# A graph network of four layers: six of 32 gather columns by TensorE, flat scans and one-hots per column

### Which function is being tuned?

```python
src, dst = sorted by dst                        # 212500 edges
x = layernorm(x + segment_sum(x[src], dst) @ W0)                          # edge stage 0
# edge stage 1: attention, 4 heads, then a GRU
feat = (x @ W_gat).reshape(N, 4, 32)
e = leaky_relu(el[src] + er[dst], 0.2)
ee = exp(e - segment_max(e, dst)[dst])
alpha = ee / segment_sum(ee, dst)[dst]
agg = segment_sum(feat[src] * alpha[:, :, None], dst)
x = layernorm(x + elu(gru(agg, x)))
# edge stage 2: both degrees are histograms of src and dst
x = layernorm(x + segment_sum((x * out_deg ** -.5)[src], dst) * in_deg ** -.5 @ W2 + b2)
# edge stage 3: a radial network on every edge, and a tensor product
x = layernorm(x + self_part(x) + segment_sum(tensor_product(x[src], sh, radial(edge)), dst) / 4)
```

### What was edited?

Edge stages 0, 1 and 2 take six columns of each chunk from TensorE (before: none, none and four). Columns are given to PSUM banks in turn, where before each had its own; a bank can serve several columns of a chunk. In the attention stage the message arrays are turned so that the 32 columns are innermost, one scan covers all 32 features of a head (ScalarE writes its factors, widened over the features, into PSUM), and ScalarE turns the result into the layout of the store. In edge stage 0 the one-hots are made column by column, each compared with one number per partition, from a bf16 ramp in SBUF. The host's key arrays follow KP. The declarations and the loads and stores that follow from this are cut below.

```diff
-KP = 4
-K0 = 0
-K2 = 4
+KP = 6
+K0 = 6
+K1 = 6
+K2 = 6
...
+    def bank(self, b, c):
+        return (b * self.k + c) % len(self.banks), (b * self.k + c) // len(self.banks)
...
     def product(self, pe, i, b, c):
 
+        at, turn = self.bank(b, c)
         if c == 0:
             pe.wait_ge(self.s.picks_made[b], i + 1)
-        pe.wait_ge(self.s.used[c], i * 2 + (b + 1))
+        pe.wait_ge(self.s.used[at], i * self.per_pair + (turn + 1))
         pe.nop(nofuse=True)
-        out = self.g.ps[:, self.banks[c], 0:self.width * TW]
+        out = self.g.ps[:, self.banks[at], 0:self.width * TW]
         for t in range(TG):
             for n in range(3):
                 last = self.nc.tensor.matmul(out, self.picks[:, b, t, c * P:(c + 1) * P],
                                              self.parts[:, t, n].rearrange("p f j -> p (f j)"),
                                              start=(t == 0 and n == 0), stop=(t == TG - 1 and n == 2))
-        last.then_inc(self.s.made[c], 1)
+        last.then_inc(self.s.made[at], 1)
...
     def take(self, dve, i, b, c):
 
-        dve.wait_ge(self.s.made[c], i * 2 + (b + 1))
-        ps = self.g.ps[:, self.banks[c], 0:self.width * TW].rearrange("p (f j) -> p f j", j=TW)
+        at, turn = self.bank(b, c)
+        dve.wait_ge(self.s.made[at], i * self.per_pair + (turn + 1))
+        ps = self.g.ps[:, self.banks[at], 0:self.width * TW].rearrange("p (f j) -> p f j", j=TW)
         self.nc.vector.tensor_tensor(self.masked[:, c], ps, bcast(self.mask[:, c, :], 1, self.width), ALU.mult)\
-            .then_inc(self.s.used[c], 1)
+            .then_inc(self.s.used[at], 1)
...
                 if column is not None:
-                    column(i, b, m)
+                    for c in range(m * K2 // RSTEPS, (m + 1) * K2 // RSTEPS):
+                        column(i, b, c)
...
                         if first:
+                            cols = bass.ds(i * (2 * J) + b * J, J)
+                            nc.vector.tensor_copy(high[:, :, :], hi[:, :, cols])
+                            nc.vector.tensor_copy(low[:, :, :], lo[:, :, cols])
+                            dve.drain()
                             for q in range(J // OH):
                                 h = q % 2
-                                if k:
-                                    col.take(dve, i, b, q)
+                                mine = range(q * k // (J // OH), (q + 1) * k // (J // OH))
+                                for c in mine:
+                                    col.take(dve, i, b, c)
                                 dve.wait_ge(oh_used[h], i * (J // OH) + (b * (J // OH) + q) // 2 + 1)
-                                cols = bass.ds(i * (2 * J) + (b * J + q * OH), OH)
+                                dve.nop(nofuse=True)
                                 for e in range(2):
-                                    nc.vector.tensor_tensor(
-                                        onehot_hi[:, h, e], bcast(iota_ps[:, 0:NP_], 1, OH),
-                                        bcast(hi[:, e, cols], 2, NP_), ALU.is_equal)
-                                    last = nc.vector.tensor_tensor(
-                                        onehot_lo[:, h, e], bcast(iota_ps[:, 0:NC_], 1, OH),
-                                        bcast(lo[:, e, cols], 2, NC_), ALU.is_equal)
+                                    for c in range(OH):
+                                        at = q * OH + c
+                                        nc.vector.tensor_scalar(onehot_hi[:, h, e, c, :], iota_b[:, :], high[:, e, at:at + 1], None, ALU.is_equal)
+                                        nc.vector.tensor_scalar(onehot_lo[:, h, e, c, :], iota_b[:, 0:NC_], low[:, e, at:at + 1], None,
+                                                                ALU.is_equal)
                                 dve.drain().then_inc(oh_made[h], 1)
-                                if k:
-                                    col.put(buf[:, b, J - k + q, :], q)
+                                for c in mine:
+                                    col.put(buf[:, b, J - k + c, :], c)
...
+        col = Columns(nc, g, sb, "e1", g.table1, k, D + H, (5, 6, 7))
...
+        wexp = g.ps[:, 0, 0:J * H].rearrange("p (h j) -> p h j", h=H)
+        rowexp = g.ps[:, 0, J * H:2 * J * H].rearrange("p (h j) -> p h j", h=H)
+        wide = [g.ps[:, 1 + 2 * n:3 + 2 * n, :].rearrange("p a (f j) -> p (a f) j", j=J) for n in range(2)]
...
-                        for j in range(J):
+                        for j in range(J - k):
...
+            @block.tensor
+            def _(pe):
+                col.free_at_first(pe)
+                pe.wait_ge(col.s.table_made, 1)
+                with pe.Fori(0, PAIRS) as i:
+                    for b in range(2):
+                        for c in range(k):
+                            col.product(pe, i, b, c)
...
                         act.wait_ge(expo_ready, i * 2 + (b + 1))
-                        nc.scalar.activation(wexp[:, :, :], expo[:, 0], ACT.Exp)
+                        nc.scalar.activation(wexp, expo[:, 0], ACT.Exp)
                         nc.scalar.activation(rowexp, expo[:, 1], ACT.Exp).then_inc(wexp_ready, 1)
+                        for h in range(H):
+                            act.wait_ge(wide_used[h % 2], i * 4 + (b * 2 + h // 2 + 1))
+                            nc.scalar.activation(wide[h % 2][:, :, 1:J], bcast(expo[:, 0, h, 1:J], 1, D), ACT.Exp)\
+                                .then_inc(wide_made[h % 2], 1)
+                        act.wait_ge(s.buf_free[b], 16 * i + 16)
                         act.wait_ge(s.scanned[b], i + 1)
+                        nc.scalar.activation(acc[:, b, :, 0:H], top[:, b].rearrange("p h j -> p j h"), ACT.Copy)
+                        nc.scalar.activation(acc[:, b, :, H:2 * H], den[:, b].rearrange("p h j -> p j h"), ACT.Copy)
+                        nc.scalar.activation(acc[:, b, :, 2 * H:ROW1], msg[:, b].rearrange("p h f j -> p j (h f)"), ACT.Copy)\
+                            .then_inc(turned[b], 1)
+                        act.wait_ge(turned[b], i + 2)
                         act.dma_start(rows_v[:, chunk_cols(i, b, ROW1)], acc[:, b].rearrange("p j f -> p (j f)"))\
                            .then_inc(s.buf_free[b], 16)
 
...
+                        col.make_mask(dve, i, b)
                         dve.drain()
-                        v.tensor_copy(er_carry[:, :], er[:, J - 1, :])
-                        dve.wait_ge(s.rows_in[b], (16 * J) * i + 16 * J)
-                        v.tensor_tensor(e2[:, :, :], gat[:, b, :, D:D + H], er[:, :, :], ALU.add)
+                        v.tensor_copy(er_carry[:, :], er[:, :, J - 1])
+                        for c in range(k):
+                            col.take(dve, i, b, c)
+                            if c:
+                                col.put(gat[:, b, J - k + c - 1, 0:D + H], c - 1)
+                            dve.drain()
+                        col.put(gat[:, b, J - 1, 0:D + H], k - 1)
+                        dve.drain()
+                        dve.wait_ge(s.rows_in[b], (16 * (J - k)) * i + 16 * (J - k))
+                        v.tensor_tensor(e2[:, :, :], gat[:, b, :, D:D + H].rearrange("p j h -> p h j"), er[:, :, :], ALU.add)
                         dve.drain()
                         v.scalar_tensor_tensor(e[:, :, :], e2[:, :, :], 0.2, e2[:, :, :], ALU.mult, ALU.max)
                         dve.drain()
-                        dve.wait_ge(s.buf_free[b], 16 * i + 16)
+                        dve.wait_ge(turned[b], i + 1)
                         for h in range(H):
-                            v.tensor_tensor_scan(acc[:, b, :, h], neg[:, :], e[:, :, h], g.carry[:, h:h + 1], ALU.add, ALU.max)
+                            v.tensor_tensor_scan(top[:, b, h, :], neg[:, :], e[:, h, :], top[:, 1 - b, h, J - 1:J], ALU.add, ALU.max)
                         dve.drain()
-                        v.tensor_tensor(expo[:, 1], e[:, :, :], acc[:, b, :, 0:H], ALU.subtract)
-                        v.tensor_tensor(e2[:, 0:1, :], bcast(neg[:, 0:1], 2, H), g.carry[:, 0:H].unsqueeze(1), ALU.add)
-                        v.tensor_tensor(e2[:, 1:J, :], bcast(neg[:, 1:J], 2, H), acc[:, b, 0:J - 1, 0:H], ALU.add)
+                        v.tensor_tensor(expo[:, 1], e[:, :, :], top[:, b], ALU.subtract)
+                        v.tensor_tensor(e2[:, :, 0:1], bcast(neg[:, 0:1], 1, H), top[:, 1 - b, :, J - 1:J], ALU.add)
+                        v.tensor_tensor(e2[:, :, 1:J], bcast(neg[:, 1:J], 1, H), top[:, b, :, 0:J - 1], ALU.add)
                         dve.drain()
-                        v.tensor_tensor(expo[:, 0], e2[:, :, :], acc[:, b, :, 0:H], ALU.subtract)
+                        v.tensor_tensor(expo[:, 0], e2[:, :, :], top[:, b], ALU.subtract)
                         dve.drain().then_inc(expo_ready, 1)
+                        col.make_picks(dve, i + b, 1 - b)
                         dve.wait_ge(wexp_ready, i * 2 + (b + 1))
```

(83 more changed lines are left out.)

21 lines of the change are left out of this document (13 added, 8 removed).

### What does the profiler show before the change?

The page is one execution under the profiler, slowest core; times in us unless marked ns, Lnnn a source line. Parts: engine busy times, 40 slices in busy tenths (PEclk is TensorE's granted clock), DMA queues, the critical chain, the costliest instruction groups (busy, mean ns, idle before and its releaser), DMA issues. The chain is left out here.

```text
span 9192.6 us, 66844 instructions
## 1 busy us (share of the span) xinstructions
PE 3461.1 (38%) x14562; PEld 2398.8 (26%) x14562; DVE 5657.2 (62%) x14979; ACT 1349.6 (15%) x4344; POOL 6799.5 (74%) x6969
## 2 busy tenths in 40 slices
PE   1111111112000000000048777777536666666663
PEld 1111111111000000000045444444325454554542
DVE  6555555553387887878744333333348787887874
ACT  0000000000000000000032111111123433434331
POOL 7777777776777777777567777777677777777775
PEclk9999999999999999999969888888755555555555
DMA  1111111111122222222223232323222222222221
GB/s 53 25 27 27 27 25 27 27 27 34 31 67 76 74 68 76 67 76 74 68 67 74 61 69 61 69 61 69 56 42 53 49 55 49 51 53 49 55 49 30
DMA packets 337625, 482.68 MB, mean 53 GB/s; under 512 B 155383, under 2 KB 297469, under 8 KB 319965
## 3 DMA queue, kind: packets, MB, share of 16 engines
q0 software_dynamic: 222624, 125.25, 9.4%
q10 hardware_dynamic: 32760, 214.49, 7.2%
q1 hardware_dynamic: 82210, 142.64, 5.6%
HBM read 215.90 MB, written 265.97 MB: 52 GB/s over the span
## 5 line engine op out<-in xcount | busy, mean ns | idle before, releaser
L1548 POOL DMA_INDIRECT e_gat<-x,idx x1664 | 1705.6, 1025 | 522.9 <-issue 506.8
L1084 POOL DMA_INDIRECT e_gat<-table,idx x1664 | 1625.7, 977 | 520.6 <-issue 506.8
L317 POOL DMA_INDIRECT e_rows<-in_x,idx x1664 | 1585.5, 953 | 508.2 <-issue 508.2
L317 POOL DMA_INDIRECT e_rows<-table,idx x1456 | 1391.0, 955 | 519.7 <-issue 471.6
L1585 PE MATMUL ps<-w3p,e_h 65*128 65x256 f32 x3328 | 1457.9, 639 | 789.0 <-DVEq L1660 746.9
L339 DVE TENSOR_TENSOR_SCAN e_rows<-cont,carry,e_rows 128x32 f32<-128x32 f32 x3328 | 619.9, 264 | 1831.0 <-DMA e_rows<-table,idx 1019.2
L1585 PEld LDWEIGHTS ps<-w3p,e_h 65*128 65x128 f32 x3328 | 1095.3, 334 | 1151.1 <-DVEq L1660 826.3
L1155 DVE TENSOR_TENSOR_SCAN e_acc<-e_wexp,carry,e_acc 128x32 f32<-128x32 f32 x6864 | 1286.4, 271 | 6.1
L287 PE MATMUL ps<-e_col_parts,e_col_picks 125*128 125x320 bf16 x6240 | 984.4, 321 | 369.5 <-DVE e_col_masked L300 369.5
L666 PE MATMUL ps<-e_onehot_lo,e_onehot_hi 128*125 128x100 bf16 x3328 | 398.1, 307 | 1660.0 <-DVEq L613 1660.0
L1197 PE MATMUL ps<-ident,b_wide 128*128 128x128 f32 x3 | 0.9, 439 | 2306.8 <-DVEq L1219 2306.8
(11 more groups left out here) (274 smaller groups left out, 3320.7 us busy)
## 6 DMA issues: line engine op xcount, KB each, us to landing
rows<-e_acc ACTq DMA_DIRECT2D x52, 2176.0 KB, 7.1
rows<-e_rows SPq DMA_DIRECT2D x104, 512.0 KB, 2.7
hidden<-e_h ACTq DMA_DIRECT2D x104, 512.0 KB, 5.2
e_h<-hidden SPq DMA_DIRECT2D x52, 1024.0 KB, 7.7
e_rows<-in_x,idx POOLq DMA_INDIRECT x1664
e_gat<-table,idx POOLq DMA_INDIRECT x1664
e_gat<-x,idx POOLq DMA_INDIRECT x1664
rows<-e_out ACTq DMA_DIRECT2D x52, 512.0 KB, 2.7
```

Of the source, the lines that this page charges most:

```text
L317: pool.indirect_dma_start(buf[:, b, j, :], None, table, bass.IndirectOffsetOnAxis(g.idx[:, b, j:j + 1], 0)).then_inc(s.rows_in[b], 16)
L1084: pool.indirect_dma_start(gat[:, b, j, :], None, g.table1[:, :], bass.IndirectOffsetOnAxis(g.idx[:, b, j:j + 1], 0)).then_inc(s.rows_in[b] ...
L1548: pool.indirect_dma_start(gat[:, b, j, :], None, g.x3[:, :], bass.IndirectOffsetOnAxis(g.idx[:, b, j:j + 1], 0)).then_inc(s.rows_in[b], 16)
```

### What were the times without the change?

| quantity | value |
| --- | --- |
| time, median of 3 | 9201.08 us (9196.39 to 9202.5) |
| time of the profiled execution | 9194.37 us |
| its span | 9192.6 us |
| GpSimd busy | 6799.5 us (74%) |
| VectorE busy | 5657.2 us (62%) |
| TensorE products busy | 3461.1 us (38%) |
| ScalarE busy | 1349.6 us (15%) |

### What was predicted before the run?

GpSimd's gathers were taken to set the pace in all three stages, with other chains taking over after the change. The sum was 9201 - 125 - 50 + 50, less some for a higher clock: 9060 us, range 8800 to 9330 us.

### What happened to the run time?

New time over old: 1.0428, so slower.

The kernel after the change took 9592.38 us (median; 9588.66 to 9597.39) against 9199.08 us beside it: the ratio is 1.0428, 95% interval 1.041 to 1.0446, so it is slower by 393 us. The prediction was 9060 us with a range of 8800 to 9330.

A forecast was written before the change was run, and what follows sets the result against it.

The forecast's parts named there:

- the 930 us of gathers taken out: All three edge stages: ceiling from fewer gathers, 52 x (7.7 + 7.7 + 2.5) = 930 us, little of it expected.
- the attention stage at 40 us a chunk, a gain of 50 us: Stage 1: VectorE gets shorter, but next picks follow the last column and maxima; 40 us a chunk, saving 50 us.
- 4.5 + 18 + 13.5 + 4 us: Stage 1 chunk: picks 4.5, first three banks until first take 18, three more columns 13.5, then 4 us.
- edge stage 0 at 38.6 us, a gain of 125 us: Stage 0: columns 24.3 us, then histogram alternating with one-hots about 14.3 us; 38.6 us a chunk, saving 125 us.
- The 0.135 us: TensorE's columns: one product estimated at 0.135 us at a granted clock of 0.98, 30 products a column.
- its strongest other way: Stages 0 and 1: clock 0.86 or below, chunks 42 to 43 us; stage 2 39 us; about 9450 us; slower 0.31.
- edge stage 2, a loss of 50 us unless the clock rises: Stage 2: two more columns add 9.5 us of TensorE; 36.5 us a chunk against 35.5, costing 50 us unless clock rises.

The follow-up runs named there:

- e4_consecutive_reads: Kernel after the change, with stage 1's message products reading 1024 consecutive values and stage 2 at four columns, not six: 9296.23 us, ratio to before 1.0106.
- e2_more_buffers: Kernel after the change, with four one-hot buffers, not two, in stage 0; four PSUM banks, not three, and exponentials in SBUF in stage 1: 9161.24 us.

### Why was the prediction wrong?

**The main cause.** A column is the rows of 128 edges, gathered by one indirect DMA or made by 30 products of TensorE. Moving six columns to TensorE in stages 0 and 1 put them into a loop in which VectorE and TensorE wait for each other, and that loop is longer than the 32 gathers were. With indirect DMA for all columns of those two stages, and all other parts of the change kept, the kernel took 9158.7 us; with the columns 9592.4 us. The 434 us are the columns' cost, and the rest of the change gained 40 us. Between the traces before and after, 204 us of the loss are in the attention stage (stage 1), 62 us in stage 0, and 128 us ahead of the first chunks of the three stages. An estimated 200 us of the loss in the two stages go with TensorE's clock, which was 0.50 behind its pauses of 4.6 to 8.2 us (worked out below).

**Right: that the gathers set the pace before, and that little of the 930 us of gathers taken out would come.** GpSimd went from being the limit to being idle for 39% and 47% of stages 0 and 1. But little became less than nothing.

**Wrong, the largest term: the attention stage at 40 us a chunk, a gain of 50 us.** It took 45.7 us (on a base of 41.7): a loss of 204 us. The loop was named rightly: VectorE's picks (its comparisons, which TensorE multiplies by), three columns ahead, three columns behind the first take (VectorE's masking of a finished column, which frees its PSUM bank), maxima, picks again. Its terms were mis-sized: 4.5 + 18 + 13.5 + 4 us were put, and 3.4 + 20.8 + 16.6 + 4.6 us measured. From picks to first take was put at 18 us and took 20.8, since each of the four message products took 2.13 us and not 1.21: the turned arrays make VectorE read the gathered rows in steps of 40 values. With 1024 consecutive values read in their place (the messages are then other numbers) the product took 1.21 us again, the stretch 17.1 us and the chunk 40.1 us. From one product's start to the next it is 2.05 us for 1024 elements after the change (2.0 ns each) against 1.13 us with the consecutive reads (1.1 ns each). The take of the sixth column came 16.6 us after the first where 13.5 were put: 2.1 us of this is column four, whose products ran slowly behind TensorE's pause, and most of the rest is the takes themselves. That three columns stand inside VectorE's loop is shown by one more PSUM bank: 39.4 us a chunk and 10.0 us from first to sixth take. Making the picks earlier, outside the tail, gave 3.2 us, their own length.

**Wrong: edge stage 0 at 38.6 us, a gain of 125 us.** It took 41.0 us. The chain was the right one (columns, then one-hots and histogram in turns of 4.6 and 1.9 us). Its columns were put at 24.3 us, 180 products at 0.135 us, and took 26.2: five columns ran at 0.136 us a product, the first at 0.195. The 0.135 us was an estimate; in stage 2 before the change the products start 0.136 us apart at a granted clock of 1.00 and 0.267 us apart at 0.50 (medians of 5300 to 6500 us), and the 0.158 us at 0.86 lies between them. The histogram and waits took 14.8 us and not 14.3. The base was off too: before the change the stage took 39.8 us and not 41, since its gathers come 1.25 us apart and the 1.29 of the attention stage was used. Four columns in place of six gave 37.3 us, and doubled one-hot buffers 39.1 us, where VectorE, busy for 35.7 us of a chunk, is likely next.

**Wrong in its cause, and left out of the sum: the clock.** The forecast gave stages 0 and 1 a high clock, because they have no f32 products, and its sum had no slow column; its strongest other way was a fall to 0.86 as TensorE gets busier, with chunks of 42 to 43 us there and 9450 us in all. No run shows that f32 products lower the clock: stage 2 has some 320 of them in 700 us before the change and after it, and its clock was 0.86 before and 0.97 after. In stages 0 and 1 the granted clock was 0.83 and 0.85, but not from load: with TensorE busy for 0.96 of stage 2 it rose from 0.86 to 0.97, with four columns and so less load in stage 0 (TensorE busy for 0.65 of the time and not 0.78) it fell to 0.76, and with 40 products of zeros put into each of two pauses of stage 0 (busy for 0.90) it rose to 0.92 and the chunk fell from 41.0 to 39.7 us. In all three the clock was higher where TensorE was busier. The fine windows of stage 1 after the change show it inside one chunk (length, busy time and instructions of PE, PEld, DVE, ACT and POOL, granted clock, DMA share, GB/s):

```profile
3282.00:3286.00 4.00, 2.92 (x20) 1.66 (x17) 0.97 (x2) 0.00 (x0) 3.08 (x4) 1.00 0.20 26
3286.00:3290.00 4.00, 0.00 (x0) 0.00 (x0) 3.42 (x13) 0.68 (x3) 3.08 (x4) 0.97 0.12 16
3290.00:3294.00 4.00, 0.87 (x4) 0.45 (x5) 3.81 (x12) 1.64 (x2) 0.34 (x1) 0.50 0.04 5
3294.00:3298.00 4.00, 4.00 (x19) 2.23 (x18) 4.00 (x3) 0.00 (x0) 0.00 (x0) 0.67 0.00 0
3298.00:3302.00 4.00, 4.00 (x29) 2.55 (x27) 3.88 (x3) 0.00 (x0) 0.00 (x0) 1.00 0.00 0
```

TensorE stops at about 3285 us, the clock goes from 1.00 to 0.50 in the pause, and the first products behind it run at half speed: 0.300 us from start to start at 0.50, where it is 0.153 us at 1.00 (medians of 3200 to 3900 us). All 80 pauses of 4.8 us and more from 2700 to 4500 us end at a clock of 0.50. The clock is a large part of the loss. In stage 0 the slow column costs 1.8 us of a chunk, and 1.2 us came back with the pauses filled (the whole kernel was 53 us shorter). In the attention stage column four took 0.222 us a product behind a pause of 5.6 us (median); with the pause cut to 1.5 us by the consecutive reads, or to 0.8 us by the fourth bank, it took 0.152 us, and in both runs some 2 us a chunk more came back than the edit itself explains. Worked out from these steps, 52 x (1.8 + 2.1) = 200 us is an estimate of what the slow columns cost in the two stages. By this estimate the chunks would take some 39.2 and 43.6 us without them, still more than the 38.6 and 40 us of the forecast. Filling the pauses of the attention stage was not tried.

**Half right: edge stage 2, a loss of 50 us unless the clock rises.** It rose, and the stage took 35.05 us a chunk against 35.11: two columns fewer for GpSimd and two more for TensorE are worth nothing. With four columns the gathers set 35.1 us; with six it is most likely TensorE, busy for 0.96 of the time.

**Left out: the start of each stage.** The table has to be loaded and split into three parts before the first column. The first chunk of stage 0 ended 58 us later, and the gap ahead of the attention stage grew by 54 us. With the columns taken out of these two stages, the two times were 81 and 295 us against 76 and 294 before, so some 106 of the 112 us belong to the columns. The gap ahead of stage 2 grew by 16 us, but 11 of these were still there without those columns; their cause is open.

### What carries over to other kernels?

When work is moved from the engine that sets the pace to two others, add up the loop that these two form (who waits for whose buffer, and how many are ahead), with the durations in the new layout: here three PSUM banks put three columns, 16 us, inside VectorE's loop, and a fourth took 6.3 us of it out, the column itself and the 2 us that it lost to the clock. Count what every stage pays once, such as preparing a table. And read TensorE's clock as a sign of pauses: here the loop of stage 1 stopped it for 8.2 and 5.8 us in a chunk and paid again behind each stop, in a column whose products started 0.22 us apart and not 0.153.

### What did the runs show of the hardware?

The granted clock in the profile's windows is 1.00 in stage 0 before the change, but the histogram's products are slow there. The trace's records of the clock begin at 4623 us. The group of 1000 to 1700 us of the kernel before:

```profile
L666 PE MATMUL ps<-e_onehot_lo,e_onehot_hi 128*125 128x100 bf16 x1104 | 132.1, 307 | 553.2 <-DVEq L613 553.2
```

132.1 / 1104 = 0.120 us each, where they take 80.4 / 1104 = 0.073 us in the kernel after the change with TensorE's pauses filled by products of zeros. The starts of neighbours are 0.107 us apart in the median before the change and 0.058 us with the pauses filled, nearly a factor of two. In the kernel after the change, in the same window, the starts are 0.107 us apart where the clock is recorded as 0.50 and 0.058 us where it is 1.00. So the granted clock of 1.00 in a stretch ahead of the first record of the clock was not what the products ran at; the step from one product to the next is the better reading.

GpSimd's indirect DMAs, of one form, came 1.28 us apart in the attention stage with 132 short scans a chunk beside them, and 1.25 us apart with four flat ones and all 32 columns gathered. At 32 a chunk that is 1.0 us, most of the 1.2 us that the chunk got shorter. It is the main part of the 61 us that this stage gained, of which 40 us were left over the whole kernel. Whether it is VectorE's work that slows them, and what in it, was not tried.

In stage 0 after the change the small bf16 operations of VectorE (the one-hots) start 0.159 us apart on average: 0.162 us from the start of one with 128 values to the next, 0.156 us from one with 100.

TensorE's clock behind a pause shows in the steps between products. In the attention stage after the change they were 0.222 us apart in the column behind a pause of 5.6 us, and 0.152 us apart behind pauses of 1.5 us (e4_consecutive_reads) and 0.8 us (e2_more_buffers; pauses are medians). All pauses of 0.5 to 2.5 us of these two runs from 2700 to 4500 us end at a granted clock of 1.00, and all of 8.2 us and more at 0.50.
